# A graph-routed expert layer on one core: indirect transfers issued without holds, the tail's small tensors in PSUM, last node batches of 28, 24 and 20

## The chip, the core and the metric

The kernel runs on one core of a Trainium2 chip. The core has a matrix engine (TensorE, PE), a vector engine (VectorE, DVE), an activation engine (ScalarE, ACT), a general engine (GpSimd, POOL) and a sync engine (SyncE, SP) that only issues transfers. The metric is the device time of one execution in microseconds, lower is better. All numbers on the profile come from one profiled execution.

## The reference

Sixteen images of 56 x 56 tokens with 64 channels go through a gated 3 x 3 convolution, a class token is put ahead of each image, and a linear recurrence is run along each image's 3137 tokens. Each of the two is followed by a layer norm where the code says so. The last part is a mixture of four experts. Its gates come from a graph attention over the first 16384 tokens (nodes) and 262144 random edges; this is what the change is about:

```python
h = (x_flat @ W_gat).reshape(M, HEADS, NUM_EXPERTS)
src = jnp.concatenate([edge_index[0], loops])
dst = jnp.concatenate([edge_index[1], loops])
e = jax.nn.leaky_relu(a_src[src] + a_dst[dst], negative_slope=0.2)
e_max = jax.ops.segment_max(e, dst, num_segments=M)
ee = jnp.exp(e - e_max[dst])
denom = jax.ops.segment_sum(ee, dst, num_segments=M)
alpha = ee / (denom[dst] + 1e-16)
agg = jax.ops.segment_sum(h[src] * alpha[:, :, None], dst, num_segments=M)
...
scores = _layernorm(agg + b_gat, ln_gamma, ln_beta).reshape(M, HEADS, NUM_EXPERTS).mean(1)
topk_s, topk_i = jax.lax.top_k(scores, TOP_K)
w = jax.nn.softmax(topk_s, axis=-1)
# out = sum over the experts of gate * (gelu(x W1 + b1) W2 + b2)
```

## The kernel before

The edges are sorted by destination on the chip, 2048 edges to each of 128 partitions. Then a **front** loop works through the convolution and the recurrence, two images at a time, and writes a row of 24 numbers per token into `table`. Once the first 16384 rows are there, POOL starts one indirect DMA per column of edges: each fetches, for 128 edges (one to a partition), the source node's row of `table` into `ring` (L819). There are 2048 of these gathers in 17 chunks (`SIZES`: 15 of 128, one of 112, one of 16). After each chunk DVE runs a segmented softmax scan over it (`scan`), SP stores the scanned chunk to `partial`, and that store frees the half of `ring` that the chunk after next is gathered into (`res_st`). While the gathers go on, the front loop ends and the expert layers of all tokens are computed in pairs of 512 tokens; for the graph's nodes the ungated outputs of the four experts are put aside in `outputs_d`.

The **tail** starts when the last chunk is scanned and stored. POOL fetches, for each of the 128 groups of 128 nodes, the scanned row of the node's last edge (128 indirect DMAs at L834, into `nrow`). They are worked off in five batches (`NODE_BATCHES`, in groups). For each batch DVE waits for its rows, merges the scanned sums with the node's self loop (L1989 to L2001; `sw` holds the two softmax weights, `msum` the merged rows), runs `gate_fn` (layer norm, the two best of four, softmax; L1857 to L1887), and multiplies the four experts' outputs by the gates, four groups at a time (L2008, from `yback`, which SP loads). PE then sums the four experts and the residual (L1100, L1101), ACT copies the sum (L1310), SP stores it. ACT does the exponentials in between (`weights` at L1298, `gate_fn` at L1228 to L1232).

POOL's order is that of the program text. Ahead of the indirect DMAs stands a **hold**, once in four transfers: POOL waits until the four transfers of the group before the previous one have landed, and only then issues on (`hold`, called from `group_landed`, `gather_group` and `node_group`). So between four and eight transfers are in flight. The transfers signal two semaphores in turn, by groups of four.

Of the kernel before, what the change touches and what calls it, by code (L numbers as in the profile page):

```python
# [33 lines left out]
P = 128  # L34
# [120 lines left out]
def build(nc, x, cls_tok, tokW1, tokb1, tokW2, tokb2, tokW3, tokb3, A_diag, Bmat, Cmat, Dvec, dtv,  # L155
# [12 lines left out]
    with ctx:  # L168
# [184 lines left out]
        def bank(n, k=1):  # L353
            return ps[:, n * NT:(n + k) * NT]

# [345 lines left out]
        def _(pool):  # L701
# [85 lines left out]
            for k in range(P):  # L787
                done = group_landed(search, k)
# [316 lines left out]
        def _(act):  # L1105
# [120 lines left out]
            def gate_fn(n, K, g):  # L1226
                act.wait_ge(S["g_sq"], n + 1)
                a(r1[:, 0:K], r1[:, 0:K], ACT.Ln, scale=1.0 / HE, bias=eps_c[:, :])  # L1228
                nc.scalar.drain()
                a(r1[:, 0:K], r1[:, 0:K], ACT.Exp, scale=-0.5).then_inc(S["g_std"], 1)  # L1230
# [4 lines left out]
            for n in range(len(GATE_BATCHES)):  # L1235
                gate_fn(n, GK, g1[:, 0:GK, :])
# [58 lines left out]
            def weights(n):  # L1295
                j0, j1 = NODE_BATCHES[n]
                act.wait_ge(S["w_in"], n + 1)
                a(sw[:, :, 0:j1 - j0, :], sw[:, :, 0:j1 - j0, :], ACT.Exp).then_inc(S["w_ex"], 1)  # L1298

            weights(0)  # L1300
            for n, (j0, j1) in enumerate(NODE_BATCHES):
                gate_fn(len(GATE_BATCHES) + n, j1 - j0, g1[:, j0:j1, :])
# [12 lines left out]
        def _(dve):  # L1315
# [304 lines left out]
            def keys_below(k0, k1):  # L1620

                for done in search:
                    dve.wait_ge(done, 16 * k1 // 2)
# [224 lines left out]
            def gate_fn(n, K, A1):  # L1848

                T, G = th[:, 0:K, :], gt[:, 0:K, :]  # L1850
                R, W = r1[:, 0:K], r2[:, 0:K, :]
                A2, A3 = g2[:, 0:K, :], g3[:, 0:K, :]

                def bc(t):
                    return t[:, :].unsqueeze(1).broadcast_to([P, K, HE])
# [15 lines left out]
                    lambda: v.tensor_tensor(A2, A2, betsum[:, :].unsqueeze(1).broadcast_to([P, K, EXPERTS]), ALU.add))  # L1871
# [7 lines left out]
                if 0 < n < len(GATE_BATCHES):  # L1879
# [5 lines left out]
                    lambda: v.tensor_reduce(R, A1, AX.X, ALU.add),  # L1885
                    lambda: v.reciprocal(R, R),
                    lambda: v.tensor_tensor(A1, A1, R.unsqueeze(2).broadcast_to([P, K, EXPERTS]), ALU.mult))  # L1887
                v.nop().then_inc(S["gt_ready"], 1)

            for n in range(len(GATE_BATCHES)):  # L1890

                dve.wait_ge(S["th_in"], 16 * (n + 1))
                gate_fn(n, GK, g1[:, 0:GK, :])
# [74 lines left out]

            dve.wait_ge(S["rows_in"], 16)
# [4 lines left out]
            for n, (k0, k1) in enumerate(NODE_BATCHES):  # L1974
# [4 lines left out]
                old, new, summed = sw[:, 0, 0:K, :], sw[:, 1, 0:K, :], msum[:, 0:K, :]  # L1979
# [7 lines left out]
                for half in range(2):  # L1987
# [9 lines left out]
                    lambda: v.reciprocal(den, den),  # L1997
# [59 lines left out]
```

## Time and profile before

| what | value |
|---|---|
| time, median of 3 runs (lowest to highest) | 3860.43 us (3852.34 to 3861.67) |
| time of the profiled execution | 3860.04 us |
| its span (first to last instruction) | 3858.2 us |
| POOL busy | 2461.5 us, 64%, 2477 instructions |
| DVE busy | 2230.5 us, 58%, 3910 instructions |
| PE busy | 2043.5 us, 53% |
| ACT busy | 1178.9 us, 31% |
| bytes moved | 247.87 MB, 64 GB/s over the span |

The profiled execution's own time is 1.8 us above its span. A share of busy time is a mean over stages of different kinds: POOL, for one, waits 571.2 us in one piece for the sort. The row of an engine at a line gives the busy time of its instructions, and, apart from it, the time that the engine stood idle ahead of them and what ended that idle time. Idle time that ended with "issue" is time in which the engine waited for nothing that the profile shows.

### The profile page before, as it was taken

The numbers are of one execution on the slowest core, as the hardware profiler recorded it, in microseconds if no ns is written. First come the engines' busy times: TensorE is split into PE (matmuls) and PEld (weight loads), VectorE is DVE, ScalarE is ACT, GpSimd is POOL, SyncE is SP. The second block draws the span as 40 slices with busy tenths as digits, with TensorE's granted clock in tenths as the row PEclk, the third lists the DMA queues.
The fourth block names the chain that finished last, engine by engine and source line by source line (L and its number), as shares of the span: only waits on it lengthen the run. The fifth ranks groups of instructions, "written<-read, shape, count | busy, mean of one in ns | idle before, by whom it ended". The sixth has DMA issues, their size and how long they took to land. (4 is left out here: it accounts for less than half of the span.)

```text
span 3858.2 us, 29569 instructions
## 1 busy us (share of the span) xinstructions
PE 2043.5 (53%) x8123; PEld 928.6 (24%) x8123; DVE 2230.5 (58%) x3910; ACT 1178.9 (31%) x1740; POOL 2461.5 (64%) x2477
## 2 busy tenths in 40 slices
PE   0464559997876868686675136775864400000035
PEld 0123444333322323232222012332321100000024
DVE  8899997886666676767767555545321020201346
ACT  0230015554543435343342124543553300000001
POOL 1000007777777777777777777777777777777674
PEclk9987889997988989798887568997986755555567
DMA  4120004543444444443332433332332411111134
GB/s 113 26 45 0 1 11 81 98 80 69 72 72 81 72 79 74 77 78 75 64 77 46 60 50 77 70 91 70 88 110 57 135 29 10 28 10 26 40 101 127
DMA packets 651929, 247.87 MB, mean 64 GB/s; under 512 B 552388, under 2 KB 632692, under 8 KB 649332
## 3 DMA queue, kind: packets, MB, share of 16 engines
q1 hardware_dynamic: 573844, 216.69, 24.0%
q0 software_dynamic: 77920, 29.29, 7.4%
q8 instruction: 66, 1.08, 0.1%
q14 instruction: 99, 0.81, 0.1%
HBM read 152.62 MB, written 91.71 MB: 63 GB/s over the span
## 5 line engine op out<-in xcount | busy, mean ns | idle before, releaser
L819 POOL DMA_INDIRECT ring<-table,src_i x2048 | 2024.2, 988 | 634.1 <-issue 521.9
L789 POOL DMA_INDIRECT ring<-keys_d,place x128 | 147.2, 1150 | 609.9 <-DVEq L1321 571.2
L1689 DVE TENSOR_TENSOR_SCAN early_i<-ns,cad,early_i 128x128 f32<-128x128 f32 (+2 forms) x68 | 26.6, 451 | 725.6 <-DMA ring<-table,src_i 725.6
L1039 PE MATMUL ps<-arena 64*128 64x512 f32 x800 | 218.0, 667 | 382.7 <-DMA arena<-xnT 252.5
L934 PE MATMUL ps<-arena,w 64*128 64x448 f32 x896 | 253.1, 644 | 184.6 <-DVE arena L1731 113.1
L1086 PE MATMUL ps<-ident,ends 128*20 128x128 f32 x6 | 1.5, 418 | 589.2 <-DVEq L1930 589.2
L1167 ACT ACTIVATE ex<-ex 128x1024 f32<-128x1024 f32 (+2 forms) x17 | 17.1, 1006 | 814.9 <-DVE ex L1704 814.9
L1245 ACT ACTIVATE arena<-ps,arena 128x1024 f32<-128x1024 f32 x200 | 212.8, 1115 | 116.2 <-PE ps L1039 116.0
L1731 DVE TENSOR_TENSOR arena<-arena,ps 128x448 f32<-128x448 f32 x297 | 172.2, 617 | 113.4 <-ACT ps L1161 111.7
L947 PE MATMUL ps<-arena,w 128*64 128x448 f32 x896 | 216.3, 606 | 39.3 <-issue 39.3
L1161 ACT ACTIVATE ps<-ps,tb 128x448 f32<-128x448 f32 x297 | 169.6, 605 | 205.9 <-PE ps L934 186.0
L1745 DVE TENSOR_TENSOR_SCAN arena<-ps,carry,arena 128x448 f32<-128x448 f32 x122 | 130.8, 1131 | 164.1 <-ACT arena L1211 164.0
L1364 DVE TENSOR_TENSOR ring<-ring 128x512 f32<-128x512 f32 (+1 forms) x231 | 203.6, 881 | 11.5 <-issue 0.8
L1901 DVE TENSOR_TENSOR arena<-ps,arena 128x1024 f32<-128x1024 f32 x68 | 83.3, 1225 | 216.2 <-PE ps L1061 215.7
L1365 DVE TENSOR_TENSOR ring<-ring 128x512 f32<-128x512 f32 (+1 forms) x231 | 202.5, 877 | 0.0
L1039 PEld LDWEIGHTS ps<-arena 64*128 64x128 f32 x800 | 74.2, 201 | 520.3 <-issue 229.6
L1050 PE MATMUL ps<-arena 128*64 128x512 f32 x800 | 193.7, 605 | 0.0
L865 PE MATMUL ps<-w,ident 128*128 128x256 f32 x490 | 127.4, 420 | 118.3 <-DVEq L1366 118.3
L924 PE MATMUL ps<-arena,w 128*64 128x448 f32 x896 | 184.0, 553 | 0.0
L796 POOL DMA_INDIRECT adst_d<-e,place x128 | 145.0, 1133 | 50.9 <-issue 48.2
L1252 ACT ACTIVATE arena<-ps,arena 128x512 f32<-128x512 f32 x200 | 126.6, 684 | 137.2 <-PE ps L1050 136.7
L834 POOL DMA_INDIRECT ring<-partial,ends_i x128 | 129.4, 1011 | 40.6 <-issue 33.0
(352 smaller groups left out, 4049.3 us busy)
## 6 DMA issues: line engine op xcount, KB each, us to landing
arena<-in_x SPq DMA_DIRECT2D x304, 110.0 KB
ring<-table,src_i POOLq DMA_INDIRECT x2048
partial<-ring SPq DMA_DIRECT2D x15, 1536.0 KB, 6.1
arena<-in_x SPq DMA_DIRECT2D x160, 140.0 KB
outputs_d<-arena SPq DMA_DIRECT2D x32, 512.0 KB
arena<-outputs_d SPq DMA_DIRECT2D x32, 512.0 KB, 5.7
arena<-xnT SPq DMA_DIRECT2D x100, 128.0 KB, 3.2
arena<-h_tok SPq DMA_DIRECT2D x50, 256.0 KB
```

The source lines that it names most:

```text
L789: g.indirect_dma_start(out=blocks[:, k, :], out_offset=None, in_=keys_d[:, :], in_offset=off(ap=place[:, k:k + 1], axis=0)).then_inc(done, 16)
L819: g.indirect_dma_start(out=ring[k % 2][:, j - FROM[k], :], out_offset=None, in_=table[0:GRAPH_NODES, :], in_offset=off(ap=src_i[:, j:j + 1 ...
L924: mm(o[lower_upper(z), :], w1[:, i, :], tap_view(s, 2 * i + z), start=i == 0, stop=False, skip_group_check=True)
L934: mm(bank(1 + (2 * i + z) % 3)[:, 0:CHUNK], w2[lower_upper(z), i * P:(i + 1) * P], h1[lower_upper(z), :], start=True, stop=True).then_inc( ...
L947: mm(bank(4)[lower_upper(z), 0:CHUNK], w3[:, i, :], prod[:, 2 * i + z, :], start=i == 0, stop=False, skip_group_check=True)
L1039: m = mm(hid[ee % 2][:, z * NT:(z + 1) * NT], fw1[lower_upper(z), ee, :], xf[q][lower_upper(z), :], start=True, stop=True)
L1050: m = mm(sy[lower_upper(h), t * NT:(t + 1) * NT], fw2[:, ee, :], hh[k % 2][:, z, ee, :], start=True, stop=True)
L1161: a(gate_of(s, t), bank(1 + t % 3)[:, 0:CHUNK], ACT.Sigmoid, bias=tb2[:, t // 2:t // 2 + 1])\
L1245: a(hh[k % 2][:, :, ee, :], hid[ee % 2].rearrange("p (z n) -> p z n", z=2), ACT.Gelu, bias=fb1[:, ee:ee + 1]).then_inc(S["hh_done"], 1)
L1364: v.tensor_tensor(d4[:, :, 0:halves], low, high2, ALU.min)
L1365: v.tensor_tensor(d4[:, :, halves:size], high, low2, ALU.max)
L1731: v.tensor_tensor(r3(prod[:, t, :]), tap_view(s, t), r3(gate_of(s, t)), ALU.mult)\
```

## The change

Three things, all in one diff. `hold` and its calls are gone; the functions that called it only say which semaphore a transfer signals. The search's two semaphores now stand for its two parts (the first 112 transfers, and the rest). In the tail, gates, softmax weights, merged rows, row sums and layer norm factors, one comparison result, and a copy of three small constants lie in PSUM banks 0, 5, 6 and 7, which the tail doesn't use otherwise (PE's sums are in banks 1 to 4). And the third and fourth node batches end at 84 and 108, not at 88 and 112, so that the last three batches have 28, 24 and 20 groups, not 32, 24 and 16. Three small copies into PSUM are added on DVE (the constants).

```diff
-NODE_BATCHES = [(0, 24), (24, 56), (56, 88), (88, 112), (112, 128)]
+NODE_BATCHES = [(0, 24), (24, 56), (56, 84), (84, 108), (108, 128)]
...
+        gates_ps = bank(5).rearrange("p (a b) -> p a b", b=EXPERTS)
+        sw_ps = bank(0)[:, 0:2 * NB * HEADS].rearrange("p (z a b) -> p z a b", z=2, a=NB)
+        rate_at = 2 * NB * HEADS
+        sums_ps = bank(0)[:, rate_at:rate_at + NB]
+        merged_ps = bank(6).rearrange("p (a b) -> p a b", b=HE)
+        small = bank(7)
...
-            def hold(done, value):
-
-                pool.wait_ge(done, value)
-                g.nop(nofuse=True)
-
             def group_landed(done, n):
 
-                if n % GROUP == 0 and n >= 2 * GROUP:
-                    m = n // GROUP
-                    hold(done[m % 2], 16 * GROUP * (m // 2))
                 return done[n // GROUP % 2]
 
             def node_group(n, j):
 
-                half = j // GROUP % 2
-                if j % GROUP == 0:
-                    of = n if j - 2 * GROUP >= NODE_BATCHES[n][0] else n - 1
-                    if of >= 0:
-                        hold(nrows[of % 2][half], node_count(of, half, j - GROUP))
-                return nrows[n % 2][half]
+                return nrows[n % 2][j // GROUP % 2]
 
             def gather_group(k, i):
 
-                half = i // GROUP % 2
-                if i % GROUP == 0 and i >= 2 * GROUP:
-                    hold(gath[k % 2][half], (gathered(k) - 16 * SIZES[k]) // 2 + 16 * (i // GROUP // 2 * GROUP))
-                elif i % GROUP == 0 and k:
-                    hold(gath[1 - k % 2][half], gathered(k - 1) // 2)
-                return gath[k % 2][half]
+                return gath[k % 2][i // GROUP % 2]
...
+            v.tensor_copy(bgat_ps, bgat[:, :])
+            v.tensor_copy(gam_ps, gam[:, :])
+            v.tensor_copy(betsum_ps, betsum[:, :])
...
-                old, new, summed = sw[:, 0, 0:K, :], sw[:, 1, 0:K, :], msum[:, 0:K, :]
+                old, new, summed = sw_ps[:, 0, 0:K, :], sw_ps[:, 1, 0:K, :], merged_ps[:, 0:K, :]
...
-                gate_fn(len(GATE_BATCHES) + n, K, g1[:, ks_n, :])
+                gate_fn(len(GATE_BATCHES) + n, K, gates_ps[:, ks_n, :], sums_ps[:, 0:K], ahead_ps[:, 0:K, :],
+                        bgat_ps, gam_ps, betsum_ps)
...
-                    gates_z = g1[:, hidx * FF:(hidx + 1) * FF, :].rearrange("p j e -> p (j e)")
+                    gates_z = gates_ps[:, hidx * FF:(hidx + 1) * FF, :].rearrange("p j e -> p (j e)")
```

On POOL, at the start of the edge gathers, this stood in the program before. `arow` is a small transfer ahead of them, and `gath00` and `gath01` are the two semaphores of a chunk's gathers:

```order
L806 DMA arow<-table,idx 128x24 [waits rows_ready]
L819 DMA ring<-table,src_i 128x24 x8
L819 DMA ring<-table,src_i 128x24 [waits gath00]
L819 DMA ring<-table,src_i 128x24 x3
L819 DMA ring<-table,src_i 128x24 [waits gath01]
```

And this stands there now. L813 is the gathers' new line, L790 are the last scatters of the stage before, and `res_st0` is the store that frees a half of `ring`:

```order
L800 DMA arow<-table,idx 128x24 [waits rows_ready]
L813 DMA ring<-table,src_i 128x24 x128
L790 DMA adst_d<-e,place 262272x4 [waits own_in1]
L790 DMA adst_d<-e,place 262272x4 x5
L790 DMA adst_d<-e,place 262272x4 [waits own_in0]
L790 DMA adst_d<-e,place 262272x4 x3
L813 DMA ring<-table,src_i 128x24 x128
L813 DMA ring<-table,src_i 128x24 [waits res_st0]
L813 DMA ring<-table,src_i 128x24 x127
```

The transfers and their order are the same; of the waits only those for a freed buffer or for an input are left, here and at the node gathers (L834, now L828).

On DVE, between the fourth and the fifth node batch, this stood before (the last of `gate_fn`, the gating, and the first merging of the last batch; `arena` is the SBUF tensor that holds `yback`, the gates, `sw` and `msum`):

```order
L1887 TENSOR_TENSOR arena<-arena 128x96
L2008 TENSOR_TENSOR arena<-arena 128x1024 x6
L1989 TENSOR_TENSOR arena<-ring,arena 128x64
L1990 TENSOR_TENSOR arena<-ring,arena 128x64
L1991 TENSOR_TENSOR arena<-arena 128x64
```

And this stands there now (`ps` is PSUM):

```order
L1879 TENSOR_TENSOR ps<-ps,arena 128x96
L2004 TENSOR_TENSOR arena<-arena,ps 128x1024 x6
L1984 TENSOR_TENSOR ps<-ring,arena 128x80
L1985 TENSOR_TENSOR ps<-ring,ps 128x80
L1986 TENSOR_TENSOR ps<-arena,ps 128x80
```

The sequence is the same; the operands are in PSUM, and the last batch has 80 columns (20 groups of 4 heads), not 64.

## Rows read from the trace of the kernel before

**Rows 1.** Busy time of POOL in two stretches of the span; (x) counts instructions.
```profile
783.00:3622.00 2839.00, 2166.60 (x2174) 0.77 0.33 66
3649.00:3818.00 169.00, 129.44 (x128) 0.67 0.38 109
```

**Rows 2.** Waits of POOL: us in total, times, longest us.
```profile
POOL ring L819 <- issue: 521.9, 1703, 1.4
POOL ring L819 <- DMA ring<-table,src_i: 112.2, 345, 2.2
...
POOL ring L789 <- issue: 36.0, 118, 0.3
```

**Rows 3.** Timeline of POOL: start, us, instruction, [idle before <-what ended it].
```profile
2377.16 0.94 POOL L819 DMA_INDIRECT ring<-table,src_i  x1 [2.19 <-DMA ring<-table,src_i]
```

**Rows 4.** Timeline: store of the fourth chunk; first gather of the sixth.
```profile
1770.44 0.33 SPq L580 DMA_DIRECT2D partial<-ring  x1
...
1803.70 0.94 POOL L819 DMA_INDIRECT ring<-table,src_i  x1 [0.30 <-issue]
```

**Rows 5.** The page's DMA issues: the chunks' stores, the last number us to landing.
```profile
partial<-ring SPq DMA_DIRECT2D x15, 1536.0 KB, 6.1
```

**Rows 6.** The node gathers' line: ns min/median/max, and us to landing.
```profile
L834 POOL DMA_INDIRECT ring<-partial,ends_i x128: 940/945/1820, 3649.1 to 3816.7; - x128
...
DMA to landing us min/median/max: 2.3/2.4/6.7
```

**Rows 7.** Timeline in the tail: DVE's gating and POOL's node gathers.
```profile
3743.12 1.22 DVE L2008 TENSOR_TENSOR arena<-arena 128x1024 f32<-128x1024 f32 x1 [0.29 <-issue]
3743.96 1.21 POOL L834 DMA_INDIRECT ring<-partial,ends_i  x1 [0.30 <-DMA ring<-partial,ends_i]
```

**Rows 8.** Timeline in the expert stage: POOL's gathers and DVE's gating from PSUM.
```profile
2439.14 0.94 POOL L819 DMA_INDIRECT ring<-table,src_i  x1 [0.30 <-DMA ring<-table,src_i]
...
2439.67 1.23 DVE L1901 TENSOR_TENSOR arena<-ps,arena 128x1024 f32<-128x1024 f32 x1 [3.19 <-PE ps L1061]
```

**Rows 9.** The front's product on DVE, by form: gate in PSUM, gate in SBUF.
```profile
L1731 DVE TENSOR_TENSOR arena<-arena,ps x297: 605/616/622, 1027.2 to 2054.8; 128x448 f32<-128x448 f32 x149
L1731 DVE TENSOR_TENSOR arena<-arena x207: 597/620/657, 154.6 to 1012.4; 128x448 f32<-128x448 f32 x104
```

**Rows 10.** The front's gate on ACT, by form: written to PSUM, to SBUF.
```profile
L1161 ACT ACTIVATE ps<-ps,tb x297: 598/608/609, 1023.2 to 2054.2; 128x448 f32<-128x448 f32 x149
L1161 ACT ACTIVATE arena<-ps,tb x207: 626/634/637, 153.1 to 1009.6; 128x448 f32<-128x448 f32 x104
```

**Rows 11.** Timeline of POOL: first and last of the node gathers.
```profile
3649.08 0.97 POOL L834 DMA_INDIRECT ring<-partial,ends_i  x1 [1.44 <-DMA partial<-fixed,idx]
...
3816.69 0.98 POOL L834 DMA_INDIRECT ring<-partial,ends_i  x1 [0.30 <-issue]
```

**Rows 12.** Timeline of DVE: first merging and first gating of batches three to five.
```profile
3766.17 0.29 DVE L1989 TENSOR_TENSOR arena<-ring,arena 128x128 f32<-128x128 f32 x1 [12.72 <-DMA ring<-partial,ends_i]
...
3785.00 1.22 DVE L2008 TENSOR_TENSOR arena<-arena 128x1024 f32<-128x1024 f32 x1 [0.19 <-issue]
...
3801.33 0.26 DVE L1989 TENSOR_TENSOR arena<-ring,arena 128x96 f32<-128x96 f32 x1 [4.55 <-DMA ring<-partial,ends_i]
...
3818.08 1.23 DVE L2008 TENSOR_TENSOR arena<-arena 128x1024 f32<-128x1024 f32 x1 [0.19 <-issue]
...
3827.13 0.23 DVE L1989 TENSOR_TENSOR arena<-ring,arena 128x64 f32<-128x64 f32 x1 [0.28 <-issue]
...
3830.19 0.23 DVE L1995 TENSOR_TENSOR arena<-ring,arena 128x64 f32<-128x64 f32 x1 [2.22 <-ACT arena L1298]
...
3842.78 1.23 DVE L2008 TENSOR_TENSOR arena<-arena 128x1024 f32<-128x1024 f32 x1 [0.19 <-issue]
```

**Rows 13.** Timeline of PE in the last batch: two sums, one after the other.
```profile
3848.50 1.89 PE L1100 MATMUL ps<-arena,ident 128*128 128x256 f32 x8
...
3850.66 1.89 PE L1100 MATMUL ps<-arena,ident 128*128 128x256 f32 x8
```

More of the change, by code:

```diff
@@ L354, in bank @@
             return ps[:, n * NT:(n + k) * NT]
+        gates_ps = bank(5).rearrange("p (a b) -> p a b", b=EXPERTS)
[4 more added lines that the diff above has]
+        small = bank(7)
+        bgat_ps, gam_ps, betsum_ps = small[:, 0:HE], small[:, HE:2 * HE], small[:, 2 * HE:2 * HE + EXPERTS]
+        den_at = 2 * HE + EXPERTS
+        score_ps = small[:, den_at:den_at + NB * EXPERTS].rearrange("p (a b) -> p a b", b=EXPERTS)
+        ahead_at = den_at + NB * EXPERTS
+        ahead_ps = small[:, ahead_at:ahead_at + NB * (EXPERTS - 1)].rearrange("p (a b) -> p a b", b=EXPERTS - 1)
         names = """consts pads_zero edges_in weights_in cls_ps cls_sb cls_in cls_st par_act par_dve wp1
@@ L787, in _ @@
             for k in range(P):
-                done = group_landed(search, k)
+                done = search[int(k >= FIRST_SEARCHED)]
                 g.indirect_dma_start(out=blocks[:, k, :], out_offset=None, in_=keys_d[:, :],
@@ L1224, in _, with gate_fn @@
             act.wait_ge(S["front_over"], FRONT_OVER)
-            def gate_fn(n, K, g):
+            def gate_fn(n, K, g, rate):
                 act.wait_ge(S["g_sq"], n + 1)
-                a(r1[:, 0:K], r1[:, 0:K], ACT.Ln, scale=1.0 / HE, bias=eps_c[:, :])
+                a(rate, rate, ACT.Ln, scale=1.0 / HE, bias=eps_c[:, :])
                 nc.scalar.drain()
-                a(r1[:, 0:K], r1[:, 0:K], ACT.Exp, scale=-0.5).then_inc(S["g_std"], 1)
+                a(rate, rate, ACT.Exp, scale=-0.5).then_inc(S["g_std"], 1)
                 act.wait_ge(S["g_e"], n + 1)
@@ L1235, in _ @@
             for n in range(len(GATE_BATCHES)):
-                gate_fn(n, GK, g1[:, 0:GK, :])
+                gate_fn(n, GK, g1[:, 0:GK, :], r1)
             hid = [bank(0, 2), bank(2, 2)]
@@ L1297, in weights @@
                 act.wait_ge(S["w_in"], n + 1)
-                a(sw[:, :, 0:j1 - j0, :], sw[:, :, 0:j1 - j0, :], ACT.Exp).then_inc(S["w_ex"], 1)
+                a(sw_ps[:, :, 0:j1 - j0, :], sw_ps[:, :, 0:j1 - j0, :], ACT.Exp).then_inc(S["w_ex"], 1)
             weights(0)
             for n, (j0, j1) in enumerate(NODE_BATCHES):
-                gate_fn(len(GATE_BATCHES) + n, j1 - j0, g1[:, j0:j1, :])
+                gate_fn(len(GATE_BATCHES) + n, j1 - j0, gates_ps[:, j0:j1, :], sums_ps[:, 0:j1 - j0])
                 for hidx in range(j0 // FF, j1 // FF):
@@ L1620, in keys_below @@
             def keys_below(k0, k1):
-                for done in search:
-                    dve.wait_ge(done, 16 * k1 // 2)
+                dve.wait_ge(search[int(k0 >= FIRST_SEARCHED)], 16 * (k1 - k0))
                 v.tensor_tensor(blocks[:, k0:k1, :], blocks[:, k0:k1, :], node_i[:, k0:k1].bitcast(f32).unsqueeze(2)
@@ L1870, in gate_fn @@
                 seq(lambda: v.tensor_tensor(A2, A2, R.unsqueeze(2).broadcast_to([P, K, EXPERTS]), ALU.mult),
-                    lambda: v.tensor_tensor(A2, A2, betsum[:, :].unsqueeze(1).broadcast_to([P, K, EXPERTS]), ALU.add))
+                    lambda: v.tensor_tensor(A2, A2, betsum.unsqueeze(1).broadcast_to([P, K, EXPERTS]), ALU.add))
                 for step in range(1, EXPERTS):
@@ L1884, in gate_fn @@
                 seq(lambda: v.tensor_tensor(A1, A1, A3, ALU.mult),
-                    lambda: v.tensor_reduce(R, A1, AX.X, ALU.add),
-                    lambda: v.reciprocal(R, R),
-                    lambda: v.tensor_tensor(A1, A1, R.unsqueeze(2).broadcast_to([P, K, EXPERTS]), ALU.mult))
+                    lambda: v.tensor_reduce(total, A1, AX.X, ALU.add),
+                    lambda: v.reciprocal(total, total),
+                    lambda: v.tensor_tensor(A1, A1, total.unsqueeze(2).broadcast_to([P, K, EXPERTS]), ALU.mult))
                 v.nop().then_inc(S["gt_ready"], 1)
```

15 lines of the change are left out of this document (7 added, 8 removed).

## The prediction

> **What bounds the kernel now.** I read the busy time of POOL by stretches first. From its first scatter at 783 us to its last gather at 3622 us POOL is busy for 2166.6 of 2839.0 us with 2174 instructions [rows 1]. The reader is to see the rest too: 672.4 us, which is 0.309 us per instruction. The search's transfers, whose gaps end with "issue" and never last over 0.3 us, have 36.0 us in 118 gaps, 0.305 each [rows 2]. That is the bare gap between two indirect transfers, not a wait, and with it POOL is full for 2166.6 + 2174 x 0.305 = 2829.7 of 2839.0 us. So from 783 us on POOL sets the time, one transfer after the other, at 0.945 us (median) [rows 6] plus 0.305 us, 1.25 us a piece. What makes a transfer longer than that, or puts a wait between two, is paid for at the end.
>
> In the tail POOL goes on from 3649.08 to 3816.69 us [rows 11], and behind it DVE: the last batch begins at 3827.13 us, not with a landing but 0.28 us after the batch before [rows 12]. So two chains end close together there, POOL's and DVE's, and a gain needs both.
>
> **The change part by part.**
>
> *The holds at the edge gathers.* A hold that finds its transfers landed costs nothing that shows: the gap is 0.30 us there too (the gather at 2439.14) [rows 8]. One that is late costs its excess over the bare gap, as 2.19 us at one place, the longest of its kind [rows 3, 2]. All gaps named for a landing: 112.2 - 345 x 0.305 = 7.0 us. The gaps named "issue": 521.9 - 1703 x 0.305 = 2.5 us, with a longest of 1.4 us, which is no bare gap; for want of another wait in the code I count most of them as holds. I take 9.0 us, bounds 7.0 and 9.5. Nothing waits in their place as far as the rows go: the only other wait inside the stretch is for the store that frees half of `ring`, and at the tightest place that I found it is issued at 1770.44 us, lands about 6.1 us later, and is needed at 1803.70 us [rows 4, 5]: 27 us of room against 9. Scan, stores and the two small indirect transfers at the end of the stretch only begin earlier. The search's semaphores now wait for the same transfers as before.
>
> *PSUM and the transfers' length.* In the tail POOL's 128 transfers take 129.44 us [rows 1], 8.5 us over 128 x 0.945. The timeline shows where: beside L2008, whose two inputs lie in SBUF, a transfer takes 1.21 us [rows 7]. Beside L1901, the same shape with one input in PSUM, it takes 0.94 us [rows 8]. After the change L2008 has one SBUF input, and so have nearly all the others; two SBUF inputs are left in the square of the layer norm (L1861), three comparisons (L1874) and the first maximum (L1989). I leave 1.0 us for these and take 7.5 us. The bounds: 8.5 us, and nothing, should the stretch have another cause.
>
> The Trainium skill has a rule on this, in *SBUF — State Buffer*, section "Who interferes with whom": a VectorE instruction with two SBUF inputs holds up a GpSimd instruction that reads SBUF, but `tensor_tensor` was not seen to stall a transfer, since (inferred there) descriptor generation needs the write interface. By that last part this term would be nothing, and the sum 3846 us; the trace's 1.21 us beside L2008 speaks against it. It is the third rival below.
>
> *PSUM and DVE's own time.* 31 of a batch's 36 instructions and each L2008 now touch PSUM. L1901, reading PSUM, lasts 1.23 us like L2008 [rows 7, 8]. L1731 was run in this very kernel with its second input in SBUF and in PSUM: medians 620 and 616 ns, the widest difference between any two of them some 25 ns [rows 9]. No row has a DVE instruction of such size that writes PSUM; the nearest is ACT's gate, 608 ns into PSUM against 634 ns into SBUF [rows 10]. I take no change, bounds 25 ns either way, which over the 73 instructions on the path at the end (two batches' 62 and eleven L2008) is 1.8 us. The three added copies fall where DVE waits for the first batch's 24 transfers, 24 x 1.25 = 30 us; without that cover they would be well under 1 us.
>
> The Trainium skill has a rule against the change here: *VectorE: DVE Perf Modes*, section "The TRN2 errata — SBUF-src ops pay a fixed extra latency per instruction", gives a fixed part of 120 cycles for a PSUM source and 58 for SBUF, an estimate of 65 ns more for each instruction at 0.96 GHz. By it the 73 would take 4.7 us more and the sum would be 3844 us; rows 9 show no such difference.
>
> *The tail put together* (times on before's clock; the 9.0 us come off afterwards). Transfer n starts at 3649.08 + 1.25 n, plus what is left of the stretch, and lands 2.4 us later [rows 6]. A batch up to its first L2008 takes 16.75 us for 24 groups (3801.33 to 3818.08), 18.83 for 32 (3766.17 to 3785.00), 15.65 for 16 (3827.13 to 3842.78, with 2.22 us of waiting for ACT, which is busy with the batch before) [rows 12]: 0.26 us more per group. A gating of four groups takes (3827.13 - 3818.08) / 6 = 1.51 us.
> - Third batch, 28 groups, last transfer 83: ready at 3649.08 + 103.75 + 0.5 + 2.4 = 3755.7; done after 17.8 + 7 x 1.51 = 28.4, at 3784.1.
> - Fourth, 24 groups, last transfer 107: ready at 3649.08 + 133.75 + 0.8 + 2.4 = 3786.0, so it waits for POOL; done at 3786.0 + 16.75 + 9.05 = 3811.8.
> - Fifth, 20 groups, last transfer 127: it starts at 3808.8 (3816.69 before), ready at 3811.2, just before DVE is free. First gating at 3811.8 + 15.65 + 4 x 0.26 = 3828.5, against 3842.78.
> - From there to the end it was 15.4 us (span end 3858.2). PE paces it with 2.16 us per four groups [rows 13], and there is one more: 17.6 us, end at 3846.1. A landing up to 1.7 us late is swallowed by the wait for ACT.
>
> So the tail is 12.1 us shorter. About 2 us of that are the new ends of the batches: with the old ones, DVE would finish the third batch at 3791.6 and the fourth at 3817.4 and the fifth would end at 3848.4.
>
> **The sum.** 9.0 + 12.1 = 21.1 us off the profiled execution's 3860.04: 3839 us. That execution lies 0.4 us under the median of 3860.43, so the two bases are alike.
>
> **The rivals.**
> 1. *A late landing is waited for elsewhere* (10%): POOL's queue is then full, and the transfer itself takes the time that the hold took. For it: with holds never more than eight are in flight, so no row shows more. Against it: the transfer right behind the longest hold takes 0.94 us, as any other [rows 3]. Only the tail is left: 3848 us.
> 2. *PSUM operands cost DVE more than rows 9 say* (7%), above all as outputs, which no row shows. The widest difference in rows 9 gives 1.8 us, 3841 us; were a PSUM operand read at half the pace, each L2008 would take 1.23 us more, DVE would pace the third, fourth and fifth batch, and the end would come near 3852 us. I price it between the two, at 3846.
> 3. *The stretch isn't due to the second SBUF input* (8%), but for instance to the transfers that run with the gating. Then POOL ends as late as before: the fifth batch is ready at 3816.69 - 0.4 + 2.4 = 3818.7 at the earliest, its first gating 16.7 us later, and the end 17.6 us after that, at 3853.0: 5.2 + 9.0 us, 3846 us.
> 4. *Slower: unheld transfers fill POOL's queue* (4%), and a full queue is emptied before the next transfer is taken. It could happen where holds were late, at least 9.5 / 2.2 or 5 times. It decides for slower once each costs more than (12.1 + 11.6) / 5 = 4.7 us; the eight transfers in flight at 1.25 us make 10 us, 50 us in all, and 3860 + 50 - 12 = 3898 us. Against it: that same transfer, behind eight in flight.
>
> **How the numbers follow.** My forecast has 70%; its own range is 3833 to 3846 (holds 7.0 to 9.5, PSUM's 1.8 us, landings up to 6.7 us late, and some us of scatter between executions, whose three times lie 9 us apart). One percent more is left for causes that I don't see. For 8 in 10 the range goes from 3830 to 3850, which takes in rivals 1 and 3 and most of 2. About 0.3% (11.6 us) is what this kernel's measurement can tell from no change, so "faster" begins under 3848.5: the forecast but for a hundredth, nearly all of rival 3, most of 2 and half of 1, 0.69 + 0.07 + 0.05 + 0.05 = 0.86. Same: the rest of those, 0.10. Slower: rival 4, 0.04.
>
> **What would show it.** POOL's line of edge gathers should have 9 us less idle time, with no gap named for a landing, and the same mean length; if the idle goes and the mean length rises, rival 1 or 4 is right. The node gathers should be 0.95 us beside the gating, and their last start should come 159 to 160 us after their first, not 167.6. DVE's gating should stay at 1.23 us, and the last batch should begin within 2 us of the last landing. I am wrong if POOL gets faster and the end doesn't follow: then look at what DVE waits for ahead of the last two batches, and at how long PE takes per four groups.

## The result, and the profile after

The changed kernel takes 3838.9 us (median of 6, 3836.42 to 3850.58); the kernel before took 3860.27 us in the same series (median of 6, 3852.23 to 3861.74). The ratio, which is that of the means, is 0.9957, with a 95% interval of [0.9947, 0.9967]: 16.6 us less (12.7 to 20.5). The medians alone lie 21.4 us apart. A second series with the same code (below, the experiment `e5_again`) gave 3842.45 us against 3857.25, ratio 0.9959 [0.9945, 0.9972]. So the change gains some 16 us, and the interval is clear of no change. The forecast of 3839 us met the first median, but its sum of 21.1 us is some 5 us too large.

The profiled execution of the changed kernel is the slowest of its six: 3850.58 us, span 3848.7 us, 9.5 us less than the span of before. Where these 9.5 us lie comes from the starts of the stages. The front delivers the first edge gather 3.5 us later (959.1 instead of 955.6 us), although nothing in it was changed; the edge gathers take 5.3 us less from first to last; the stretch to the first node gather 0.6 us less; from there to the span's end, the tail in what follows, it is 3848.7 - 3646.7 = 202.0 us instead of 209.1 [rows 11]: 7.1 us less. In the second series' profile the same four are -1.0, -11.1, -0.5 and -6.1 us, 18.7 in all. The edge gathers differ most between the two, and the next rows say why.

The waits of POOL (total, times, longest):

```profile
POOL ring L813 <- issue: 624.2, 2048, 0.3
POOL ring L783 <- issue: 38.7, 127, 0.3
POOL ring L828 <- issue: 38.7, 127, 0.3
```

L813, the edge gathers, had 521.9 + 112.2 us of idle time [rows 2]; now it is 624.2 us, no gap is longer than 0.3 us and none is named for a landing. POOL's row by line, and then a stretch with all node gathers (after its length come the busy times of PE, PEld, DVE, ACT and POOL, the granted clock of PE, the share of the DMA engines' time and GB/s):

```profile
L813 POOL DMA_INDIRECT ring<-table,src_i x2048 | 2028.8, 991 | 624.2 <-issue 624.2
```

```profile
3646.00:3808.00 162.00, 57.43 (x218) 46.69 (x219) 85.10 (x169) 11.73 (x37) 121.69 (x128) 0.68 0.39 111
```

The gathers' mean is 991 ns here and 988 ns in the second profile; the 4.6 us that they take longer than before's 2024.2 us differ between executions (last section). The 128 node gathers are busy for 121.69 us instead of 129.44 [rows 1]. Beside DVE's gating they are no longer stretched, and the gating keeps its length [rows 7], as the timeline of POOL and then DVE shows:

```profile
3773.66 0.95 POOL L828 DMA_INDIRECT ring<-partial,ends_i  x1 [0.30 <-issue]
3774.91 0.95 POOL L828 DMA_INDIRECT ring<-partial,ends_i  x1 [0.31 <-issue]
```

```profile
3773.77 1.22 DVE L2004 TENSOR_TENSOR arena<-arena,ps 128x1024 f32<-128x1024 f32 x1 [0.28 <-issue]
```

The first node gather, and the last of the fourth and of the fifth batch (the timeline of POOL; compare [rows 11]):

```profile
3646.70 0.97 POOL L828 DMA_INDIRECT ring<-partial,ends_i  x1 [1.43 <-DMA partial<-fixed,idx]
...
3781.16 0.95 POOL L828 DMA_INDIRECT ring<-partial,ends_i  x1 [0.30 <-issue]
...
3806.15 0.94 POOL L828 DMA_INDIRECT ring<-partial,ends_i  x1 [0.30 <-issue]
```

From first to last it is 159.45 us instead of 167.6. And DVE in the tail, the rows that answer to [rows 12]: the last gating of the third batch, the first instruction of the fourth and the fifth, the fifth's wait for ACT's weights, its first gating:

```profile
3781.29 1.22 DVE L2004 TENSOR_TENSOR arena<-arena,ps 128x1024 f32<-128x1024 f32 x1 [0.28 <-issue]
3786.38 0.27 DVE L1984 TENSOR_TENSOR ps<-ring,arena 128x96 f32<-128x96 f32 x1 [3.87 <-DMA ring<-partial,ends_i]
...
3813.34 0.25 DVE L1984 TENSOR_TENSOR ps<-ring,arena 128x80 f32<-128x80 f32 x1 [1.41 <-DMA ring<-partial,ends_i]
...
3817.84 0.24 DVE L1990 TENSOR_TENSOR arena<-ring,ps 128x80 f32<-128x80 f32 x1 [3.60 <-ACT ps L1292]
...
3831.56 1.22 DVE L2004 TENSOR_TENSOR arena<-arena,ps 128x1024 f32<-128x1024 f32 x1 [0.19 <-issue]
```

Here the reader sees where the missing 5 us of the tail are. The fourth batch begins 5.2 us after the start of its last transfer (3781.16 to 3786.38) and the fifth 7.2 us after it (3806.15 to 3813.34), where the forecast had 2.4; and the wait for ACT is 3.60 us instead of 2.22. What makes ACT late is to be read from the timelines of PE, ACT and SP, in that order (a **block** is PE's sum of four groups, one row at L1094 and one at L1095; a pair is two blocks):

```profile
3808.07 0.79 PE L1095 MATMUL ps<-arena,ident 128*128 128x256 f32 x2
3810.95 2.86 PE L1094 MATMUL ps<-arena,ident 128*128 128x256 f32 x8 [2.09 <-DVEq L2007]
```

```profile
3814.70 0.38 ACT L1304 ACTIVATE arena<-ps 128x256 f32<-128x256 f32 x1 [5.42 <-PE ps L1095]
3817.23 0.38 ACT L1304 ACTIVATE arena<-ps 128x256 f32<-128x256 f32 x1 [2.14 <-PE ps L1095]
3817.51 0.30 ACT L1292 ACTIVATE ps<-ps 128x160 f32<-128x160 f32 x1
```

```profile
3804.94 0.43 SPq L657 DMA_DIRECT2D out<-arena  x1
3805.41 0.86 SPq L646 DMA_DIRECT2D arena<-h_tok  x1
```

PE stands idle for 2.09 us in the middle of the batch, ahead of its second block. The row names DVE's gating of that block, but DVE did it at 3804.69, six microseconds earlier. By the program PE waits there for `hr` too, the buffer with the pair's residual `h`, and SP issues its load only at 3805.41. (The third thing that it waits for, ACT's copy of an earlier block, was done in the batch before.) SP's loop waits for the gating of both halves of a pair, for its loads of `y`, before it stores the pair before and loads the `h` of the next; and the third batch now ends on the first half of a pair, so that this gating comes a whole batch later. That is a theory so far, and the experiments test it.

### The profile page after: what moved, and what is told of

The parts are those of the page before. It is cut to its first block, busy times and chain, and to the rows that moved or that the text cites. A ratio compares the mean times of both kernels' runs of the same rounds, so it can differ in the third digit from the quotient of the medians.

```text
span 3848.7 us, 28970 instructions
## 1 busy us (share of the span) xinstructions
PE 2049.5 (53%) x8123; PEld 930.1 (24%) x8123; DVE 2230.3 (58%) x3913; ACT 1178.3 (31%) x1740; POOL 2460.4 (64%) x2477
## 4 chain that ended last, share of the span: by engine, by line
POOL 63%; issue 20%; DVE 9%; DVEq 5%; PE 2%; ACT 0%; DMA 0%; POOLq 0%; ACTq 0%
POOL ring L813 53%; DVE ring L1358 5%; DVEq L1360 4%; POOL adst_d L790 4%; POOL ring L783 4%; POOL ring L828 3%; DVE ring L1359 1%; PE ps L1094 0%; PE ps L928 0%; DVE arena L1724 0%; DVE ring L1381 0%; DVE ring L1526 0%; PE ps L918 0%; DVE arena L2004 0%; DVE arena L1738 0%
## 5 line engine op out<-in xcount | busy, mean ns | idle before, releaser
L813 POOL DMA_INDIRECT ring<-table,src_i x2048 | 2028.8, 991 | 624.2 <-issue 624.2
L1155 ACT ACTIVATE ps<-ps,tb 128x448 f32<-128x448 f32 x297 | 169.6, 604 | 209.1 <-PE ps L928 189.2
L790 POOL DMA_INDIRECT adst_d<-e,place x128 | 147.7, 1154 | 49.7 <-issue 49.7
L928 PEld LDWEIGHTS ps<-arena,w 64*128 64x128 f32 x896 | 73.8, 202 | 333.4 <-DVE arena L1724 174.6
```

The costliest lines, as they stand in the source:

```text
L790: g.indirect_dma_start(out=adst_d, out_offset=off(ap=place[:, k:k + 1], axis=0), in_=own_a[:, k, :], in_offset=None).then_inc(done, 16)
L813: g.indirect_dma_start(out=ring[k % 2][:, j - FROM[k], :], out_offset=None, in_=table[0:GRAPH_NODES, :], in_offset=off(ap=src_i[:, j:j + 1 ...
L928: mm(bank(1 + (2 * i + z) % 3)[:, 0:CHUNK], w2[lower_upper(z), i * P:(i + 1) * P], h1[lower_upper(z), :], start=True, stop=True).then_inc( ...
```

## The experiments

The theory: the holds cost 9 to 10 us; two SBUF inputs stretch the node gathers by 8; behind that DVE's tail is limited not by POOL's last start but by **late landings** (the loads of `y` fill the DMA engines just then) and by **PE's wait for h**, which makes ACT's copies late and, behind them, the weights that DVE waits for. The rivals are those of the prediction, and for the tail: that PE's pace of 2.16 us a block alone makes ACT late, or that the new batch ends eat their gain.

| run | time us | ratio to before [95%] | tail us |
|---|---|---|---|
| e1 no holds | 3846.05 | 0.9969 [0.9958, 0.9981] | 208.7 |
| e2 PSUM only | 3854.05 | 0.9988 [0.9979, 0.9997] | 204.3 |
| e3 batch ends only | 3856.48 | 1.0000 [0.9991, 1.0009] | 208.2 |
| e4 change, old ends | 3842.49 | 0.9962 [0.9949, 0.9976] | 207.1 |
| e5 change again | 3842.45 | 0.9959 [0.9945, 0.9972] | 203.1 |
| e6 change, h first | 3835.30 | 0.9944 [0.9930, 0.9957] | 197.5 |
| e7 old ends, h first | 3841.78 | 0.9954 [0.9940, 0.9968] | 202.7 |
| e8 h first, y late | 3842.31 | 0.9957 [0.9943, 0.9971] | 196.9 |
| e9 no loads of y | 3835.35 | 0.9940 [0.9926, 0.9953] | 197.9 |
| e10 gates in SBUF | 3847.06 | 0.9971 [0.9961, 0.9982] | 208.3 |
| e11 before, h first | 3855.49 | 0.9991 [0.9982, 1.0000] | 207.1 |
| e12 h first, four ahead | 3838.95 | 0.9949 [0.9935, 0.9962] | 197.3 |

Times are medians; the kernel before took 3856.95 us beside e1 to e4, 3857.25 beside e5 to e8 and 3859.84 beside e9 to e12. The tail is that of one profile.

**e1, the holds.** The kernel before without `hold` and its calls (and `keys_below` waiting as in the change).

```
-                    hold(gath[k % 2][half], (gathered(k) - 16 * SIZES[k]) // 2 + 16 * (i // GROUP // 2 * GROUP))
...
-                    hold(gath[1 - k % 2][half], gathered(k - 1) // 2)
```

> The kernel before without its holds, and nothing else of the change (operands in SBUF, old batch ends). The prediction's steps: the idle time of POOL at the edge gathers falls from 634 to about 624 us with no gap named for a landing, their mean length stays at 988 ns, the tail keeps its 209 us, and the time falls by 9 to 10 us. Rival (the late landing is waited for elsewhere): the idle falls, the mean length rises to 993 ns (10 us over 2048), and the time falls by under 3 us.

The time falls by 10.9 us between the medians (12.0 by the ratio). POOL's waits, and the line of the edge gathers:

```profile
POOL ring L801 <- issue: 624.2, 2048, 0.3
```

```profile
L801 POOL DMA_INDIRECT ring<-table,src_i x2048 | 2022.1, 987 | 624.2 <-issue 624.2
```

The idle is gone (634.1 to 624.2 us), the mean length did not rise, the tail is that of before. The first rival is out, and so is the fourth: with the transfers unheld no gap is over 0.3 us.

**e2, PSUM alone.** The changed kernel with the holds and the old batch ends put back.

> The operands moved to PSUM alone, with the holds and the old batch ends. The prediction's steps: node gathers from first to last 160 instead of 167.6 us, mean 0.95 instead of 1.01 us; the old batch ends lose some 2 us of it, so the tail (first node gather to the span's end) is 199 to 201 us instead of 209.1 and the time falls by 8 to 10 us. Rival (PSUM costs DVE more): gate parts longer by over 0.5 us a batch, a fall under 5 us. Neither theory expects anything ahead of the tail.

POOL does what was forecast: 158.9 us from first to last node gather, 120.9 us busy. The end does not follow: the tail falls by 4.9 us, the time by 2.9 us (4.6 by the ratio). This is the miss of the study's first half. DVE's rows in e2 show why: it waits for ACT for 3.44 us ahead of the fourth batch's L2009, which was 0.46 us in the kernel before, and for 2.84 us ahead of the fifth's.

```profile
3795.82 0.26 DVE L2009 TENSOR_TENSOR arena<-ring,ps 128x96 f32<-128x96 f32 x1 [3.44 <-ACT ps L1310]
...
3823.90 0.22 DVE L2009 TENSOR_TENSOR arena<-ring,ps 128x64 f32<-128x64 f32 x1 [2.84 <-ACT ps L1310]
```

**e3, the batch ends alone.**

```
-NODE_BATCHES = [(0, 24), (24, 56), (56, 88), (88, 112), (112, 128)]
+NODE_BATCHES = [(0, 24), (24, 56), (56, 84), (84, 108), (108, 128)]
```

> The new batch ends alone, in the kernel before. By the prediction's working with POOL's old pace (1.315 us a transfer in the tail): last batch ready at 3819.1, first gating 16.7 us later, end 17.6 us after that, 3853.4 instead of 3858.2, so 4.8 us less; the trace after showed 1.4 us of waiting for ACT more than forecast behind the fourth batch, which would leave 3.4 us. Rival (the odd ends, 21 and 27 in units of four groups, make PE wait for the load of h and eat the gain): PE idle over 2 us ahead of the block 22, and a fall under 2 us.

No gain that shows, against 3.4 to 4.8 us expected: the interval is 3.5 us either way, and the tail is 0.9 us shorter. Batches three, four and five begin 5.9, 6.6 and 5.7 us after the start of their last transfer, where the expectation had 2.4 in all three: late landings, by its own rows. The rival's sign, over 2 us of idle PE ahead of block 22, is not there either: it is 1.03 us.

**e4, the change with the old ends** (the same line the other way round).

> The changed kernel with the old batch ends (24, 32, 32, 24, 16). By the prediction the new ends are worth about 2 us, so this one is 2 us slower than the changed kernel, 3841 us, 19 us under the kernel before. Rival (the new ends cost what they gain, by late landings ahead of two batches instead of one and by PE's wait): the same as the changed kernel or up to 3 us faster, the tail 199 to 201 us against 202.0 in the profile of the changed kernel, and no idle PE over 1 us between two blocks of the fourth batch.

The time is that of the changed kernel (3842.49 here, 3838.9 and 3842.45 there), so by time the new ends are worth nothing that could be told. By the tails they are worth 4 to 5 us (207.1 against 202.0 and 203.1), and PE stands idle for 2.10 us between two blocks of the fourth batch, where the rival had none over 1, and for 2.52 us in the third. DVE's waits for ACT ahead of the fourth and the fifth batch:

```profile
3784.26 0.25 DVE L1990 TENSOR_TENSOR arena<-ring,ps 128x96 f32<-128x96 f32 x1 [4.67 <-ACT ps L1292]
...
3811.97 0.22 DVE L1990 TENSOR_TENSOR arena<-ring,ps 128x64 f32<-128x64 f32 x1 [2.58 <-ACT ps L1292]
```

**e5, the changed kernel once more.**

> The changed kernel once more, for a second profile and times on the same chip as the three below. If the 8 to 12 us between its own executions lie in the edge gathers (mean length 991 ns in the profile of after, 986 to 988 in the four profiles of the experiments so far, so up to 8 us over 2048), a profile at the median shows 987 ns there and the same tail of 202 us; if they lie in the tail, 987 to 991 ns and a tail under 195 us.

The gathers' mean is 988 ns, the tail 203.1 us: the first of the two cases. The difference between the two executions, 9.2 us of span, lies ahead of the tail: 4.5 us ahead of the first edge gather and 5.8 us in the edge gathers, while the tail is 1.1 us longer in e5.

**e6, h first.** SP's loop over the pairs turned round; every transfer is the same.

```
             for m in range(GRAPH_PAIRS):
+                if m:
+                    store_out(OUT_PAIRS + m - 1)
+                    if m + 1 < GRAPH_PAIRS:
+                        load_h(OUT_PAIRS + m + 1)
                 for z in range(2):
                     hidx = 2 * m + z
                     if hidx + BACK < 2 * GRAPH_PAIRS:
                         sp.wait_ge(S["yb_read"], hidx + 1)
                         load_y(hidx + BACK)
-                if m:
-                    store_out(OUT_PAIRS + m - 1)
-                    if m + 1 < GRAPH_PAIRS:
-                        load_h(OUT_PAIRS + m + 1)
```

> The changed kernel with SP's loop over the pairs turned round: store and load of h ahead of the loads of y that wait for the gating of the next batch; nothing else. Theory (the tail fell short because PE waits for h in the middle of a batch, ACT's copies come late behind it, and DVE's next batch waits for ACT): no idle PE over 1 us inside a batch, the wait for ACT ahead of the last batch's L1990 falls from 3.60 to under 1 us, tail 199 instead of 202.0 us, 3 us less. Rival (late landings alone): the wait only moves, tail 201.5 to 202.5 us, same time.

The fifth batch's wait for ACT, and PE in the middle of the fourth:

```profile
3799.63 0.24 DVE L1990 TENSOR_TENSOR arena<-ring,ps 128x80 f32<-128x80 f32 x1 [0.38 <-ACT ps L1292]
```

```profile
3793.92 0.59 PE L1095 MATMUL ps<-arena,ident 128*128 128x256 f32 x2
3794.36 1.89 PE L1094 MATMUL ps<-arena,ident 128*128 128x256 f32 x8
3796.08 0.60 PE L1095 MATMUL ps<-arena,ident 128*128 128x256 f32 x2
```

PE's idle time is gone, the wait falls from 3.60 us (4.20 in e5) to 0.38, and the tail by 5.6 us against e5, more than the 3 expected; 1.3 us of that lie behind the last batch's first gating, where the two executions differ (last section). The idle time alone doesn't tell the whole delay. In e5 it is only 1.16 us, but the block behind it takes 3.75 us where it takes 1.89 here:

```profile
3800.27 3.75 PE L1094 MATMUL ps<-arena,ident 128*128 128x256 f32 x8 [1.16 <-issue]
```

```profile
3800.20:3804.20 4.00, 3.93 (x10) 3.22 (x11) 2.17 (x5) 0.00 (x0) 0.00 (x0) 0.53 0.83 315
```

The granted clock over that block is 0.53 in e5, near the lower of its two levels (0.50, which is 1.2 GHz); in e6 the same block runs at 1.00. From the start of the fourth batch's first block to that of its third it is 9.85 us in e5, 9.97 in the profile of after and 5.89 in e6. PE's first two blocks vary without a late `h` too (5.81 to 7.32 us in the last batch, last section), so by these rows the late `h` is worth some 2.5 to 4 us of it. The median time is 7.1 us less than in e5 on the same chip; each of its five times lies under each of e5's five, though the two intervals overlap. PE's wait for h is shown. This is the best version of the study: by the ratio it beats the kernel before by 21.6 us.

**e7, the same with the old ends.**

> The same turn of SP's loop with the old batch ends (24, 32, 32, 24, 16). Theory (with the operands in PSUM and the old ends the fourth batch begins early enough to wait 4 us for ACT, which waits for PE, which waits for h): the fourth batch's gate part falls from 20.87 to about 17 us, tail from 207.15 to 203 us, 4 us less than with the old ends alone. Rival (the fourth batch waits because PE's 2.16 us per block is slower than DVE's 1.51): the gate part stays over 19.5 us and the tail over 206 us.

```profile
3787.13 0.25 DVE L1990 TENSOR_TENSOR arena<-ring,ps 128x96 f32<-128x96 f32 x1 [3.82 <-ACT ps L1292]
...
3813.32 0.22 DVE L1990 TENSOR_TENSOR arena<-ring,ps 128x64 f32<-128x64 f32 x1 [1.01 <-ACT ps L1292]
```

The tail is the theory's (202.7). The fourth batch's gate part, from its first merging to its first gating, is the rival's (20.08 us): its wait only falls from 4.67 to 3.82 us, and the gain came with an earlier landing and in the fifth batch. So both are at work. By its rows PE has 0.62 us of idle time left in the third batch; the rest of the wait fits eight blocks at PE's 2.16 us against DVE's 1.51, 5.2 us in all, where the new ends have seven blocks. This was not tested by itself. Between this run and e6 only the batch ends differ, and both ran on one chip: with `h` loaded first the new ends are worth 5.2 us of the tail and 6.5 us between the medians (5.5 between the means), and four of e6's five times lie under all five of e7's.

**e8, loads of y later.** As e6, with `hidx = 2 * (m - 1) + z` and `if m and ...` in the loads of `y`.

> The turned loop, and the loads of y one pair later, so that fewer of them (512 KB each) are under way when the last gathers of the next batch land. Theory (they make those landings late, 5.2 and 7.2 us from the last transfer's start to the batch's start instead of 2.4): the fourth batch starts within 3.5 us of its last transfer and the fifth within 4.5, tail 197 us, 2 us less than with the turned loop alone. Rival (late landings have another cause): 5 us as before, tail as with the turned loop alone.

The fourth batch begins 3.3 us after its last transfer, the third 5.5, and the fifth is behind DVE; the tail is 196.9, half a microsecond under e6. The time, 3842.31 us (3835.41 to 3843.15), is no gain on e6: its median is 7.0 us higher. So the landings move with the loads, and what that is worth stays open.

**e9, no loads of y.**

```
-                for z in range(2):
-                    hidx = 2 * m + z
-                    if hidx + BACK < 2 * GRAPH_PAIRS:
-                        sp.wait_ge(S["yb_read"], hidx + 1)
-                        load_y(hidx + BACK)
...
-                    dve.wait_ge(yin[hidx % BACK], 16 * (hidx // BACK + 1))
+                    dve.wait_ge(yin[hidx % BACK], 16)
```

> The changed kernel without the 24 loads of y behind the first eight (the gating reads the y that is there, so this part of the result is left out of the computation); h is then loaded first too, so the one to compare is the kernel with the turned loop. Theory (these 12 MB make the last landings of batches 3 to 5 late): each of these batches starts 2.4 to 3 us after its last transfer, or with DVE free; third batch 4 us earlier than with the turned loop, fourth 2 and fifth 3 us earlier, tail 194 instead of 197.5 us. Rival (the landings are late by their own queue or by the stores and h): still 4 us or more from transfer to start, tail over 196.5 us.

The last transfer and the first instruction of the fourth and the fifth batch (POOL, then DVE):

```profile
3775.42 0.94 POOL L823 DMA_INDIRECT ring<-partial,ends_i  x1 [0.30 <-issue]
```

```profile
3800.56 0.94 POOL L823 DMA_INDIRECT ring<-partial,ends_i  x1 [0.30 <-issue]
```

```profile
3777.83 0.27 DVE L1979 TENSOR_TENSOR ps<-ring,arena 128x96 f32<-128x96 f32 x1 [2.27 <-DMA ring<-partial,ends_i]
...
3803.86 0.25 DVE L1979 TENSOR_TENSOR ps<-ring,arena 128x80 f32<-128x80 f32 x1 [0.62 <-DMA ring<-partial,ends_i]
```

2.4 us and 3.3 us instead of 5.2 and 7.2; the third batch 2.45. The stretch ahead of the fourth batch's start, first with the loads of `y` (after), then without (e9); the last two columns are the share of the DMA engines' time (a transfer counts whole where it starts, so it can pass 1) and GB/s:

```profile
3778.00:3786.00 8.00, 6.17 (x30) 5.12 (x29) 3.67 (x4) 1.15 (x3) 6.02 (x7) 1.00 1.03 377
```

```profile
3772.30:3777.90 5.60, 5.60 (x28) 4.93 (x27) 2.76 (x4) 1.15 (x3) 4.10 (x5) 1.00 0.38 102
```

With the loads the DMA engines are full, without them they are busy for four tenths. That the loads of `y` make the landings late is shown; the missing holds don't, since with holds in place the fourth batch began 4.9 us (before) and 4.8 us (e2) after its last transfer. The three batches begin 4.1, 2.1 and 2.5 us earlier than in e6, as expected. The tail does not: 197.9 us, not 194. From the last batch's first gating to the end it took 19.45 us here and 17.14 in e6, 1.7 us of it in the last store (4.63 us from its issue to the end, 2.9 in e6) and 0.6 in PE's first two blocks. So the loads cost the last batches 2 to 2.5 us, and none of that reached the end in this run.

**e10, the gates in SBUF.** `gates_ps` replaced by `g1` in the calls of `gate_fn` and in `gates_z`.

> The changed kernel with the gates alone back in SBUF, so that L2004 has two inputs in SBUF again. The prediction's step (the second input in SBUF is what stretches a transfer): transfers beside L2004 take 1.20 us again, those beside the other DVE work 0.95, the node gathers' busy time rises from 121.5 by about 6 us and their extent to 165 us; the tail grows by 2 to 5 us. Third rival of the prediction (the stretch comes with the transfers of that time): no transfer over 1.0 us beside L2004, extent 159 to 160 us as before this edit.

POOL and DVE in the third batch, and POOL's busy time:

```profile
3769.69 1.20 POOL L828 DMA_INDIRECT ring<-partial,ends_i  x1 [0.30 <-issue]
3771.20 1.20 POOL L828 DMA_INDIRECT ring<-partial,ends_i  x1 [0.30 <-issue]
```

```profile
3770.36 1.23 DVE L2004 TENSOR_TENSOR arena<-arena 128x1024 f32<-128x1024 f32 x1 [0.28 <-issue]
```

```profile
3633.00:3802.00 169.00, 58.38 (x220) 47.42 (x220) 85.72 (x170) 11.60 (x37) 128.83 (x128) 0.67 0.38 107
```

The stretch is back: the 27 gathers that overlap an L2004 have a mean of 1.19 us, the 31 such in the changed kernel 0.94. POOL is busy for 128.83 us, and it is 166.3 us from first to last. The tail, 208.3 us, grew by 5 to 6, a little over what was expected. The third rival is out: the second input in SBUF does it.

**e11, h first in the kernel before** (the edit of e6).

> The kernel before with SP's loop turned round and nothing else. Theory (PE's wait for h was there before too, but mostly under POOL's pace): PE's idle time inside a batch goes, the wait for ACT ahead of the last batch falls from 2.22 to under 0.6 us, the tail from 209.1 to about 207 us, 2 us less in time. Rival (it is worth as much there as in the changed kernel, whose tail it cut by 4.5 to 5.6 us): tail 204 us, 5 us less.

The tail is 207.1 us as the theory had it; the wait for ACT falls from 2.22 to 1.03 us, not to under 0.6. PE's idle time goes from the fourth batch (0.61 us before) but not from the third (1.39 and 1.19 us). In time it is 0 to 7 us less. The wait was there before, and cost little.

**e12, weights four copies ahead** (`AHEAD = 4` in e6's kernel).

> The changed kernel with the turned loop, and ACT's weights of the next batch four copies ahead of a batch's end instead of three. Theory (what is left of the waits for ACT is the order of its copies): the fourth batch's gate part falls from 17.45 to 16.4 us, the fifth starts 1 us earlier, tail 196.3 instead of 197.5 us. Rival (ACT then holds four copies back until the next batch lands, and PE and the loads of h behind them): tail 198 us or more.

The fourth batch's wait for ACT falls from 1.20 to 0.41 us and the fifth begins 1.75 us earlier than in e6, but from its first gating to the end it takes 18.65 us (17.14), and the tail is 197.3. All of these 1.5 us lie in PE's first two blocks (last section), which the edit doesn't touch. The time, 3838.95 us, is not better than e6's. No gain that shows.

## Why the prediction was right, and where it was not

*The holds, 9.0 us:* right, and a little too small: 9.9 us of idle time by the waits, 10.9 us of time in e1. Taking the gaps named "issue" beyond 0.305 us for holds was right too: after the change the longest is 0.3 us. Nothing took their place. What they cost differs between executions, though: the idle time at the edge gathers is 634.1, 634.2, 641.0 and 636.9 us in the four profiles with holds (before, e2, e3, e11) and 624.0 to 624.2 us in the ten without, so it is 10 to 17 us.

*The transfers' length, 7.5 of 8.5 us:* right: 7.8 us of busy time in the change (129.44 to 121.69), 8.2 us from first to last start, 8.7 in e2, and 7 of them come back with the gates alone in e10. The Trainium skill's observation in *SBUF — State Buffer*, "Who interferes with whom", that `tensor_tensor` was not seen to stall a transfer, does not carry over to these indirect transfers on POOL: 0.94 us beside a second input in PSUM, 1.20 us beside one in SBUF.

*DVE's own time, nothing:* right. L2004 is 1.22 us, and a batch of 24 groups takes 16.80 us up to its first gating, 16.75 before [rows 12], so the second rival is out. The bound of 25 ns either way was read too narrowly from [rows 9]: it is the most by which a PSUM form exceeds an SBUF form (622 against 597 ns), and the other way it is 52 ns (657 against 605); nothing hung on it. The fixed part in the Trainium skill's *VectorE: DVE Perf Modes*, "The TRN2 errata — SBUF-src ops pay a fixed extra latency per instruction", 120 cycles for a PSUM source against 58, would be an estimate of some 2 us a batch; no run here shows it.

*The tail, 12.1 us:* this step failed; it was 7.1 us in the profile, 6.1 in e5. The prediction wrote that a transfer "lands 2.4 us later" and made each batch ready by it. 2.4 us is the median of [rows 6]; the last transfers of the later batches aren't median ones. It was there to be read before: the fourth batch began at 3801.33 us [rows 12], and in the same trace its last transfer had started 4.9 us earlier:

```profile
3796.39 1.21 POOL L834 DMA_INDIRECT ring<-partial,ends_i  x1 [0.30 <-issue]
```

Against the forecast's clock the fifth batch began 3.9 us late. The rest is the wait for ACT, taken as 2.22 us from a row in which it was half hidden: an earlier batch finds ACT further behind, so 1.4 us more. "A landing up to 1.7 us late is swallowed by the wait for ACT" failed for the same reason: ACT was late by PE's wait for `h`, and the wait grew. The sign that the prediction named, that POOL gets faster and the end doesn't follow, is what the tail shows in part and e2 plainly. Without the loads of `y` (e9) the third, fourth and fifth batch begin 106.7, 136.8 and 162.8 us after the first node gather; the forecast, on its own clock, had 106.6, 136.9 and 162.7. So the order of the batches was worked out rightly, and these two waits were left out of it. With h first (e6) the tail is 197.5 us, 11.6 less than before, but that it comes near the forecast is in part chance: the fifth batch still begins 2.6 us late there, and the wait for ACT is 1.8 us less than the forecast's.

*The new ends, "about 2 us":* not settled for the change as it stands: 4 to 5 us by the tails of single profiles, nothing by time, and nothing that shows in the kernel before (e3). With `h` first it is more than the forecast, 5 to 6 us by tail and by time (e6 against e7). "With the old ones ... 3848.4" was too good: it put DVE's third batch next to the fourth and let ACT follow at once, where e4 waits 4.67 us.

*The sum:* 9.9 + 7.1 = 17.0 us in place of 21.1, close to the measured 16.6. That the median came out at 3838.9, where the forecast had 3839, is luck: the mean of the same six runs is 3841.5, and the second series has 3842.45.

## What to carry to other kernels

A median landing time is no ready time: where the next batch waits for the last of many transfers, read the start of the waiting instruction against the start of that transfer, for each batch, and ask what else fills the DMA engines then. When one engine in a chain is made faster, the waits that were half hidden behind it grow; look at the in-order queues (here SP's waits for `y` ahead of its loads of `h`) and turn them so that the load needed next is issued first. Where indirect transfers run beside a DVE instruction with two inputs in SBUF, it pays to move one of the inputs to PSUM (0.94 instead of 1.20 us a transfer here), but the gain reaches the end only where POOL, and not what follows it, sets the end.

## What the hardware showed beside

*The front's matmuls take one of two times.* Between 145 and 300 us, a stretch that no edit touches, the same 390 matmuls of the same code are busy for 109.42 us in the profile of after and 105.47 in e5 (the clock is 0.87 in both rows):

```profile
145.00:300.00 155.00, 109.42 (x390) 39.86 (x390) 140.59 (x194) 58.48 (x90) 0.00 (x0) 0.87 0.24 44
```

```profile
145.00:300.00 155.00, 105.47 (x390) 38.55 (x390) 144.15 (x197) 58.30 (x90) 0.00 (x0) 0.87 0.24 44
```

All 14 profiles fall into two groups, 104.9 to 105.5 us (8) and 108.3 to 110.7 us (6), and the search's first transfer starts at 583.3 to 585.3 us in the one, 586.6 to 587.5 in the other. Over all 14 the granted clock of the stretch is 0.87 to 0.88 in the eight and 0.85 to 0.87 in the six; whether it makes the matmuls longer or goes with something else is not shown. The edge gathers' busy time lies between 2020.4 and 2028.8 us without regard to the code. Together these make up to some 12 us, of the size of the differences between executions of one kernel (9.5 us for before and 14.2 for the change in the first series); their cause is open.

*PE's first sums of a batch take 3.4 to 3.8 us.* The first eight matmuls of the last batch, after 9.2 us of idle PE in both, in the profile of after and in e5:

```profile
3832.87 3.40 PE L1094 MATMUL ps<-arena,ident 128*128 128x256 f32 x8 [9.20 <-DVEq L2007]
...
3838.70 1.89 PE L1094 MATMUL ps<-arena,ident 128*128 128x256 f32 x8
```

```profile
3822.33 3.78 PE L1094 MATMUL ps<-arena,ident 128*128 128x256 f32 x8 [9.21 <-DVEq L2007]
```

The granted clock over this first block is 0.63 in the one and 0.50 (1.2 GHz) in the other, and later blocks take 1.89 us at 1.00 (2.4 GHz). In e5 the block behind it takes 2.44 us. From the first start of the last batch to the start of its third block it is 5.83 us in the profile of after, 7.13 in e5, and 5.81 to 7.32 over all 14 profiles: up to 1.5 us at the end, about what the last edits of the study were worth.
